# Attention scores in tiles of two heads, with value products and row maxima placed by a table

### Which function is being tuned?

```python
x = x + 0.5 * ffn(layernorm(x))     # 16 experts of 64, best 2 weighted, plus a shared one of 256
x = x + attn(layernorm(x))
x = x + 0.5 * ffn(layernorm(x))

def attn(x):
    q, k, v = heads(x @ Wq + bq), heads(x @ Wk + bk), heads(x @ Wv + bv)
    scores = where(causal, q @ k.T / sqrt(8), -1e12)
    return merge(softmax(scores) @ v) @ Wm + bm
```

### What does the change do?

Units of 256 or 128 queries put two heads side by side in one score bank, with one exponential for both. Diagonal turns of the first two query blocks put both heads of a pair in one bank for each group, with one reduction and with mask matmuls that cover both heads. A round has 22 turns where it had 26. The places of the turns and of the value products in TensorE's stream come from two tables; a value product was issued after the scores of the next unit, and the table puts it later, between the tiles of the second or third unit after its own. What the last round weaves in starts one unit later, and the four-bank ring one unit later too. In the last feed-forward chunk the places of the early turns move, the early turns include "max0" and one of the second half, and the projections of the last chunk stand later among the turns that remain.

```diff
-HALF0 = [(0, p, i, 0) for i in range(TC) for p in range(PAIRS)]
-HALF1 = [(1, p, i, piece) for i in range(TC) for p in range(PAIRS) for piece in range(2)]
+BOTH = -1
+DIAGONAL = [(i, p) for i in range(TC) for p in ([BOTH] if 2 * (i + 1) * P <= CH else range(PAIRS))]
+HALF0 = [(0, p, i, 0) for i, p in DIAGONAL]
+HALF1 = [t for i in range(TC) for t in [(1, p, i, 1) for i1, p in DIAGONAL if i1 == i] + [(1, p, i, 0) for p in range(PAIRS)]]
...
-TURNS_AT = turns_at()
-EARLY = TURNS.index("max0")
+TURNS_AT = {(0, 0): (0,), (0, 2): (1,), (1, 1): (2,), (1, 2): (3,), (1, 3): (4,), (3, 0): (5,), (3, 1): (6,),
+            (4, 1): (7,), (4, 3): (8, 9), (5, 1): (10,), (5, 3): (11,), (6, 2): (12,), (6, 3): (13,), (7, 1): (14,),
+            (7, 2): (15,), (8, 0): (16,), (8, 1): (17,), (8, 3): (18,), (9, 2): (19,), (9, 3): (20,), (11, 1): (21,)}
+VALUES_AT = {(0, 2): 10, (1, 0): 11, (3, 1): 0, (4, 1): 1, (5, 0): 2, (5, 3): 3, (6, 2): 4, (7, 1): 5, (8, 0): 6,
+             (9, 0): 7, (10, 0): 8, (11, 1): 9}
+EARLY = TURNS.index("max0") + 2
 NPB = 3
-NLAST = ((NN - 1) * NU + 1) * HQ
...
-HEADS = (0, 2, 1, 3)
+
+
+def tiles_of(u):
+
+    if 2 * unit_shape(*UNITS[u])[1] <= CH:
+        return [range(PAIRS), range(PAIRS, HQ)]
+    return [(0,), (2,), (1,), (3,)]
+
+
+TILES = [(u, x, heads) for u in range(NU) for x, heads in enumerate(tiles_of(u))]
+NTILE = len(TILES)
+FIRST_TILE = [[v for v, x, heads in TILES].index(u) for u in range(NU)]
+
+
...
+NLAST = tile_no((NN - 1) * NU + 2, 0)
...
-    places = [(2, 0), (2, 1), (3, 0), (4, 0), (5, 0), (6, 0), (7, 0), (8, 0), (9, 0)]
+    places = [(f, 0) for f in range(2, NF)] + [(NF - 1, 1)]
...
-    return ST_BANKS[i % len(ST_BANKS)] if i < NLAST else LAST_BANKS[(i - NLAST) % len(LAST_BANKS)]
+    if i < NLAST:
+        return ST_BANKS[i % len(ST_BANKS)]
+    place = (i - NLAST) % st_ring(i)
+    return st_bank(NLAST - len(ST_BANKS) + place - 1) if place else LAST_EXTRA_BANK
+
+
+def st_ring(i):
+
+    return len(ST_BANKS) + (i >= NLAST)
...
-                for place, h in enumerate(HEADS):
-                    i = U * HQ + place
+                for place, heads in enumerate(tiles_of(u)):
+                    i, h, n = tile_no(U, place), heads[0], len(heads)
                     act.wait_ge(st_psum, i + 1)
-                    act.activation(pr[:, U % NPB, h, 0:w], ps[:, st_bank(i), 0:w], ACT.Exp).then_inc(exp_done, 1)
-
...
-                half, p, i, piece = turn
+                half, pair, i, piece = turn
                 diag = half == piece
                 w = (i + 1) * P if diag else CH
-                for g in range(2):
-                    r = g * GROUP
-                    ins = pe.matmul(ps[:, banks[g], 0:w], Qs[r:r + ROWS, b, n, half, p, i * P:(i + 1) * P],
-                                    Ks[r:r + ROWS, b, n, piece, p, 0:w], start=True, stop=not diag)
+                heads = range(PAIRS) if pair == BOTH else (pair,)
+                for x, p in enumerate(heads):
+                    for g in range(2):
+                        r = g * GROUP
+                        ins = pe.matmul(ps[:, banks[g], x * w:(x + 1) * w],
+                                        Qs[r:r + ROWS, b, n, half, p, i * P:(i + 1) * P],
+                                        Ks[r:r + ROWS, b, n, piece, p, 0:w], start=x == 0, stop=not diag)
                 if diag:
                     for x in range(2):
                         for g in range(2):
                             r = g * GROUP
-                            ins = pe.matmul(ps[:, banks[g], i * P + x * GROUP:w], eye2[r:r + GROUP, x, :],
-                                            mask2[r:r + GROUP, x, x * GROUP:P], start=False, stop=x == 1)
+                            dst = ps[:, banks[g], 0:len(heads) * w].rearrange("q (h k) -> q h k", h=len(heads))
+                            moved = mask2[r:r + GROUP, x, x * GROUP:P].unsqueeze(1)\
+                                .broadcast_to([GROUP, len(heads), P - x * GROUP])
+                            ins = pe.matmul(dst[:, :, i * P + x * GROUP:w], eye2[r:r + GROUP, x, :], moved,
+                                            start=False, stop=x == 1)
                 ins.then_inc(a_psum, 1)
...
-            def scores_t(U, x):
+            def scores_t(U, x, heads):
                 N, (cc, j) = U // NU, UNITS[U % NU]
-                (b, n), i = divmod(N, NQ), U * HQ + x
-                g, p = divmod(HEADS[x], PAIRS)
-
-                ge(pe, exp_done, i + 1 - len(ST_BANKS if i < NLAST else LAST_BANKS))
+                (b, n), i = divmod(N, NQ), tile_no(U, x)
+
+                ge(pe, exp_done, i + 1 - st_ring(i))
                 if x == 0 and j == 0:
 
                     pe.wait_ge(shift_loaded[cc], (N + 1) * 2 * 16)
                 w = unit_shape(cc, j)[1]
                 if i == NLAST:
                     pe.wait_ge(a_done, turn_no(NN, OLD) + 1)
-                r = slice(g * GROUP, g * GROUP + SHIFT + 2)
-                pe.matmul(ps[:, st_bank(i), 0:w], Ks[r, b, n, j // TC, p, (j % TC) * P:(j % TC + 1) * P],
-                          Qs[r, b, n, cc, p, CH - w:CH], start=True, stop=True).then_inc(st_psum, 1)
+                for place, h in enumerate(heads):
+                    g, p = divmod(h, PAIRS)
+                    r = slice(g * GROUP, g * GROUP + SHIFT + 2)
+                    ins = pe.matmul(ps[:, st_bank(i), place * w:(place + 1) * w],
+                                    Ks[r, b, n, j // TC, p, (j % TC) * P:(j % TC + 1) * P],
+                                    Qs[r, b, n, cc, p, CH - w:CH], start=True, stop=True)
+                ins.then_inc(st_psum, 1)
...
-                if k == EARLY + 7:
+                if k == EARLY + 6:
                     turn_xa(NCH - 1, FRONT_BANK)
-                if k == EARLY + 9:
+                if k == EARLY + 8:
                     pe.wait_ge(v_ready, NCH - 1)
                     project_qk(NCH - 1, 0)
+                if k == EARLY + 10:
+                    project_qk(NCH - 1, 1)
                 if k == EARLY + 11:
-                    project_qk(NCH - 1, 1)
-                if k == EARLY + 13:
                     project_v(NCH - 1)
             pe.wait_ge(v_ready, NCH)
             for U in range(NN * NU):
                 N, u = U // NU, U % NU
-                for x in range(HQ):
-                    scores_t(U, x)
-                    for k in TURNS_AT[u, x]:
+                for x, heads in enumerate(tiles_of(u)):
+                    scores_t(U, x, heads)
+                    for k in TURNS_AT.get((u, x), ()):
                         if N + 1 < NN or k == OLD:
                             a_turn(N + 1, k)
-                if U:
-                    pv(U - 1)
+                    if (u, x) in VALUES_AT:
+                        v = VALUES_AT[u, x]
+                        if v <= u or N:
+                            pv((N if v <= u else N - 1) * NU + v)
                 if N == NN - 1:
 
-                    k = 0 if u < TC else 1
-                    if u in (0, TC):
+                    k = 0 if u < TC + 1 else 1
+                    if u in (1, TC + 1):
                         if k == 1:
                             pe.wait_ge(xa_added, 1)
...
+            pv(NN * NU - 2)
...
-                half, p, i, piece = turn
+                half, pair, i, piece = turn
                 w = (i + 1) * P if half == piece else CH
-                dst = m2[:, N % 2, p:HQ:PAIRS, i, piece] if half else mmx[:, N % 2, 0, p:HQ:PAIRS, i]
-                dve.reduce_max(dst, ps[:, banks[0]:banks[1] + 1, 0:w], AX.X).then_inc(a_done, 1)
+                old = m2[:, N % 2, :, i, piece] if half else mmx[:, N % 2, 0, :, i]
+                if pair == BOTH:
+                    dve.reduce_max(old.rearrange("q (g p) -> q g p", p=PAIRS),
+                                   ps[:, banks[0]:banks[1] + 1, 0:PAIRS * w].rearrange("q g (p k) -> q g p k", p=PAIRS),
+                                   AX.X).then_inc(a_done, 1)
+                else:
+                    dve.reduce_max(old[:, pair:HQ:PAIRS], ps[:, banks[0]:banks[1] + 1, 0:w], AX.X).then_inc(a_done, 1)
```

More of the change, by code:

```diff
@@ L85, in turn_no @@
     return N * NTURN + k - (1 if N or k > OLD else 0)
[L88 to L93, removed]
-        half, p, i, piece = turn
[L95 to L108, removed]
-TURNS_AT = turns_at()
-EARLY = TURNS.index("max0")
+TURNS_AT = {(0, 0): (0,), (0, 2): (1,), (1, 1): (2,), (1, 2): (3,), (1, 3): (4,), (3, 0): (5,), (3, 1): (6,),
[4 more added lines that the diff above has]
+EARLY = TURNS.index("max0") + 2
 NPB = 3
-NLAST = ((NN - 1) * NU + 1) * HQ
 G_BANK, U_BANKS, C_BANK, EXTRA_BANK, Y_BANK, FRONT_BANK, SIDE_BANK = 0, (1, 2), 3, 4, 6, 5, 7
 O_BANK, A_BANKS, ST_BANKS = 0, ((1, 2), (3, 4)), (5, 6, 7)
-LAST_BANKS = (4, 6, 7, 5)
+LAST_EXTRA_BANK = 4
 PROJ_BANKS = (1, 2, 3)
@@ L124, with tile_no @@
 EARLY_BANKS = (4, 5)
-HEADS = (0, 2, 1, 3)
+def tiles_of(u):
[5 more added lines that the diff above has]
+FIRST_TILE = [[v for v, x, heads in TILES].index(u) for u in range(NU)]
```

(48 more changed lines are left out.)

### Where does the old version spend its time?

One profiled execution on the slowest core, in us unless ns is written; L12 is line 12 of the kernel. 1 busy time (PEld: TensorE's weight loads), 2 busy tenths in 40 slices (PEclk: granted clock), 3 DMA queues, 4 the chain that ended last, 5 costly groups with the idle time before them and its releaser, 6 DMA issues.

```text
span 506.0 us, 8865 instructions
## 1 busy us (share of the span) xinstructions
PE 450.6 (89%) x3192; PEld 243.8 (48%) x3192; DVE 375.1 (74%) x799; ACT 323.4 (64%) x689; POOL 185.4 (37%) x195
## 2 busy tenths in 40 slices
PE   1599999999967899898999899999888999999995
PEld 0376666666543333332333333333343777777773
DVE  2959767778777888888878888888735687676853
ACT  4355667564535687877866877778787646554542
POOL 6655545544471303031212212030312345454554
PEclk9889999999997799999979999999999999999999
DMA  8700000312723210202020020000000000000000
GB/s 253 178 1 12 1 2 0 126 42 83 247 91 123 88 41 3 85 2 85 3 84 1 10 77 3 2 2 2 3 1 0 2 0 3 1 22 21 2 21 21
DMA packets 21548, 22.01 MB, mean 43 GB/s; under 512 B 2944, under 2 KB 17152, under 8 KB 21504
## 3 DMA queue, kind: packets, MB, share of 16 engines
q1 hardware_dynamic: 21504, 21.45, 13.9%
HBM read 11.74 MB, written 9.44 MB: 42 GB/s over the span
## 4 chain that ended last, share of the span: by engine, by line
PE 65%; ACT 12%; DVE 12%; issue 5%; POOL 4%; DMA 1%; POOLq 0%; ACTq 0%; DVEq 0%
PE ps L934 14%; PE ps L922 10%; ACT pr L708 8%; PE ps L729 7%; PE ps L731 6%; PE ps L730 6%; DVE m L1208 5%; PE ps L894 4%; PE ps L789 3%; PE ps L773 3%; PE ps L786 3%; PE ps L787 3%; ACT xn L505 2%; POOL rstd L408 2%; POOL hl L447 2%
## 5 line engine op out<-in xcount | busy, mean ns | idle before, releaser
L708 ACT ACTIVATE pr<-ps 128x512 f32<-128x512 f32 (+3 forms) x384 | 159.7, 495 | 50.1 <-PE ps L922 49.9
L1208 DVE TENSOR_REDUCE m<-ps 128x2 f32<-128x1024 f32 (+3 forms) x128 | 125.8, 1021 | 25.2 <-PE ps L894 18.6
L447 POOL TENSOR_TENSOR hl<-pr,hh 128x512 fp32r<-128x512 f32 x80 | 103.4, 1294 | 107.3 <-ACT hh L548 107.2
L922 PE MATMUL ps<-Qs,Ks 50*128 50x512 bf16 (+3 forms) x384 | 98.2, 336 | 10.6 <-ACT pr L708 6.1
L486 POOL TENSOR_SCALAR_AFFINE_SELECT pr<-pr 128x512 f32<-128x512 f32 x64 | 41.9, 655 | 177.4 <-ACT pr L708 177.3
L1125 DVE TENSOR_TENSOR pr<-ps,pr 128x512 f32<-128x512 f32 x80 | 55.1, 689 | 57.1 <-ACT pr L518 46.0
L518 ACT ACTIVATE pr<-ps 128x512 f32<-128x512 f32 x80 | 47.7, 596 | 60.4 <-PE ps L731 59.5
L894 PE MATMUL ps<-Ks,Qs 48*128 48x512 bf16 (+3 forms) x384 | 74.9, 338 | 11.0 <-DVE m L1208 10.0
L934 PE MATMUL ps<-pr,Vs 128*9 128x512 f32 (+3 forms) x768 | 82.1, 500 | 2.7 <-ACT pr L708 1.7
L922 PEld LDWEIGHTS ps<-Qs,Ks 50*128 50x128 bf16 x384 | 28.2, 94 | 93.4 <-ACT pr L708 81.1
L1208 DVE TENSOR_REDUCE mmx<-ps 128x2 f32<-128x256 f32 (+3 forms) x64 | 51.4, 823 | 11.1 <-PE ps L900 10.4
(11 more groups left out here) (127 smaller groups left out, 621.0 us busy)
## 6 DMA issues: line engine op xcount, KB each, us to landing
rows<-oT SPq DMA_DIRECT2D x48, 128.0 KB
Qs<-rows SPq DMA_DIRECT2D x16, 256.0 KB, 3.5
Ks<-rows SPq DMA_DIRECT2D x16, 256.0 KB, 4.2
rows<-pads SPq DMA_DIRECT2D x2, 1024.0 KB, 9.5
out_dram<-x SPq DMA_DIRECT2D x4, 256.0 KB, 2.3
x<-in_x SPq DMA_DIRECT2D x1, 768.0 KB, 10.1
oT<-in_w_gate SPq DMA_DIRECT2D x1, 640.0 KB, 4.6
oT<-in_w_up SPq DMA_DIRECT2D x1, 640.0 KB, 6.1
```

Source lines behind the costliest of these rows:

```text
L447: pool.tensor_tensor(hl[:, g % 2, :], hid_h[:, g % 2, :], hh[:, g % 2, :].bitcast(F32), ALU.subtract)\
L708: act.activation(pr[:, U % NPB, h, 0:w], ps[:, st_bank(i), 0:w], ACT.Exp).then_inc(exp_done, 1)
L922: pe.matmul(ps[:, st_bank(i), 0:w], Ks[r, b, n, j // TC, p, (j % TC) * P:(j % TC + 1) * P], Qs[r, b, n, cc, p, CH - w:CH], start=True, sto ...
L1208: dve.reduce_max(dst, ps[:, banks[0]:banks[1] + 1, 0:w], AX.X).then_inc(a_done, 1)
```

### How fast was the old version?

| | |
|---|---|
| median of 3 runs | 509.87 us |
| profiled execution, its own time | 507.79 us |
| its span | 506.0 us |
| TensorE busy | 450.6 us, 89% |
| VectorE busy | 375.1 us, 74% |
| ScalarE busy | 323.4 us, 64% |
| GpSimd busy | 185.4 us, 37% |
| one middle round of attention | 27.1 us |

### What did the forecast say?

The order of TensorE's stream was taken to set the round, with VectorE the floor after the change. From 509.9 us, 14.7 us over seven rounds and 0.7 us ahead of the loop came off: 494.5 us, range 485 to 506.

### What happened to the run time?

The edit saved 3.0% of the run time.

The changed kernel takes 492.21 us, the median of 4 runs (491.48 to 498.55), and the kernel before 509.08 us in the same comparison. The ratio is 0.970, with a 95% interval of 0.962 to 0.979. The profiled execution took 491.48 us, its span is 489.8 us.

A forecast was written before the change was run, and what follows sets the result against it.

The forecast's parts named there:

- rounds of 25.0 us: Middle rounds of the attention loop: 25.0 us each, 2.1 us less than before, with some stalls remaining; 14.7 us over seven rounds.
- ScalarE waits 6.0 us a round for scores: Attention loop: ScalarE's exponentials waited 34.2 us for scores in 155 us, or 6.0 us a round.
- 22.6 us of work on VectorE: Middle round of the attention loop: VectorE would need about 22.6 us after the change and become the floor.
- 0.6 us of VectorE a round: Attention loop: merging four pairs of reductions was to take 0.6 us of VectorE's work from each round.
- ScalarE's shorter work: Attention loop: fewer, wider exponentials were to save 1.4 us of ScalarE a round by mean durations.
- The 0.7 us ahead of the loop: Ahead of the attention loop: a gain of 0.7 us from VectorE having less left to do.
- the 1.5 us behind it: Ahead of the loop: VectorE would have about 1.5 us less left to do, half of which was counted.
- The later front: Last round: the serial front of the second feed-forward, moved one unit later; no gain assumed, though it might end after the round.
- the prediction's way to a slower kernel: TensorE blocks in order, rounds stay at 27.1 us, the later front lengthens the end: 512 us; slower had chance 0.10.

### Why was the prediction right, and its reason wrong?

- **The time was right, its cause was not.** Forecast were 494.5 us and rounds of 25.0 us; measured were 492.21 us and 25.06 us. A round is one batch and group of four heads, in twelve units of 128 keys each. The prediction put the gain down to the value products, which would stand later in TensorE's stream and starve ScalarE less. The main cause is the work that was merged, and at the old places above all the merging of the small reductions of the row maxima on VectorE, so that a round has 22 exchanges between TensorE and VectorE where it had 26. With the reductions merged in the kernel before, value products and score tiles as they were, it took 494.75 us and a round 25.41 us, against 27.11 us. With the shared score tiles added, but value products, maxima and last round placed as before, it took 492.07 us and a round 25.05 us, like the full change.
- **The step that failed** is the one from "ScalarE waits 6.0 us a round for scores, and a whole value product runs meanwhile" to "so the place of the value products sets the round". The wait was read well, but not what stood behind it where the maxima crowd. Three of the twelve units of a round took 2.66 to 3.08 us each, where ScalarE had 2.06 us of exponentials, since TensorE stopped in order at a maximum for VectorE, and the value product and the next score tiles stood behind it. The later value products alone, with nothing merged, gave 512.80 us and 27.45 us a round, 0.3 us longer than before.
- **That the round came out at 25.0 us was luck.** The prediction did not add it up: it took 25.0 us between 22.6 us of work on VectorE and the 27.1 us of before. The mechanism that was to give the 2.1 us gave nothing alone, and another gave 2.05 us.
- **ScalarE's wait was traded, not removed.** In the changed kernel it waits 2.1 us a round for scores and 2.8 us for value products, which now hold its three buffers longer; with both merges at the old places it waits 5.1 us for scores. Both make the same round.
- **The merged reductions were sized as work, not as path.** The prediction gave them 0.6 us of VectorE a round, and VectorE lost 0.52 us with them alone. The round lost 1.70 us: 1.10 us in the three units in which nine turns crowded (eight reductions of maxima and one transpose of them), and the rest in the first two units. Merging also put the maxima of the second half in another order; the five units in which only the order changed took 10.23 us before and 10.23 us with the reductions merged. VectorE's work was forecast well, 22.6 us against 22.4 us measured, but that it is the floor now is not shown: it is idle for 2.7 us of the 25.06 us.
- **ScalarE's shorter work was nearly off the path at the old places.** Counted by mean durations it was 1.4 us a round. By busy time it is about 0.65 us (20.60 to 19.95 us when the tiles are shared on top of the merged reductions), since neighbouring activations overlap: before the change 137 exponentials of 602 ns on average make 82.5 us, and their busy time is 71.9 us. It shortened the round by 0.36 us; the shared tiles alone gave 507.08 us, no gain that can be told from nothing. With the new places of value products and maxima the tiles matter more: the changed kernel with the tiles apart took 26.76 us for a round at the full clock, 1.7 us more than with them (one run, with six places moved by a tile or two). So it is the merges that make the gain, and how it divides between the two depends on the places.
- **The two tables, of the maxima and of the value products, must be read as a pair.** With both merges, a round took 25.05 us with both placements old, 25.07 us with both new, 25.61 us with late value products and the old rule of the maxima, and 27.25 us with old value products and the new table of the maxima. In that last one the longest unit, 3.26 us, is again one in which three reductions of maxima stand. Both tables new cost nothing and bring nothing in a middle round against both old.
- **Start and end.** The 0.7 us ahead of the loop did not come, and the 1.5 us behind it were worked out from no row. ScalarE loaded the table of the exponential at 164.39 us, before at 164.51 us, behind its own work for the last projections, and the exponentials of the fifth unit of the first round start at 175.65 us in both traces. The later front did cost a little, as the prediction's way to a slower kernel had it: the transposes of the routing weights waited 1.24 us for VectorE behind the last value products. In the span the rounds' 14.4 us are joined by 2.4 us that the profiled execution of before lost to a half-speed stretch of TensorE's clock, and about 0.6 us go the other way.

### What carries over to other kernels?

Where an in-order engine hands many small pieces to another through two buffers, count the exchanges in the crowded stretch and not the busy time of a round: here four exchanges fewer, worth 0.52 us of work, shortened the round by 1.70 us. An undo of one placement out of two that belong together can cost as much as the change gained (27.25 us a round, where the change has 25.06 us and the kernel before 27.11 us) and point at the wrong cause; doing each part alone in the old kernel settled it. Look at the longest units of a loop, and at what stands ahead of the late instruction in its engine's stream, before its releaser is named the cause.

### What did the runs show of the hardware that was not expected?

With late value products and single narrow tiles, some rounds ran in part at half of TensorE's clock. The kernel with the tiles apart and the reductions merged shows it; these are stretches of one of its rounds, with the length first, then PE and the other engines, and the granted clock third from the end:

```profile
216.00:220.00 4.00, 3.94 (x38) 1.17 (x35) 4.00 (x4) 3.30 (x9) 1.27 (x2) 1.00 0.00 0
220.00:222.00 2.00, 1.53 (x16) 0.44 (x16) 0.88 (x2) 1.42 (x6) 0.91 (x2) 1.00 0.00 0
...
225.00:228.00 3.00, 2.27 (x22) 1.04 (x24) 2.31 (x4) 3.00 (x10) 1.27 (x2) 1.00 0.01 3
228.00:240.00 12.00, 11.43 (x78) 3.35 (x80) 6.57 (x8) 5.23 (x14) 1.27 (x2) 0.53 0.14 48
```

TensorE was busy for 2.27 of 3.0 us, then the clock went from 2.4 to 1.2 GHz and was still there at 240 us, although TensorE counted as busy for 95% of the time from 228 us. The next but one round of the same run went through the same idle stretch at the full clock, again 2.27 of 3.0 us busy, and took 26.76 us where this one took 30.69 us:

```profile
285.00:286.00 1.00, 0.91 (x12) 0.46 (x13) 0.71 (x3) 1.00 (x4) 0.64 (x1) 1.00 0.00 0
286.00:287.00 1.00, 0.80 (x9) 0.35 (x7) 1.00 (x2) 1.00 (x4) 0.36 (x1) 1.00 0.00 0
287.00:288.00 1.00, 0.56 (x4) 0.24 (x6) 0.60 (x1) 1.00 (x5) 0.27 (x1) 1.00 0.04 8
```

With nothing merged every round fell, to a mean clock of 0.74 to 0.87, and the kernel took 552.60 us. The Trainium skill, on the page "TensorE: Matmul & The Clock Gate", section "What's actually happening", says that the gate follows how busy the array has been of late. The trace agrees as far as the fall to a mean of 0.53 came behind the stretch with 2.27 of 3.0 us busy; the other round shows that such a stretch alone does not decide it. Why one round fell and another with the same stretches did not stays open.
